# GIN pass of a graph network: another order of the work of ScalarE and VectorE within a pipeline step

### What is the reference?

```python
e = edge_attr @ W_edge + b_edge                    # 50000 x 128 @ 128 x 256
msg = relu(x[src] + e)
agg = segment_sum(msg, dst, num_segments=x.shape[0])
h = (1.0 + eps) * x + agg
h = relu(h @ W1 + b1) @ W2 + b2
mean, var = jnp.mean(h, axis=0), jnp.var(h, axis=0)  # over all nodes
```

### What was edited?

In a step ScalarE did h1, h2, h0, attributes, edge bias, messages. It now does messages, h0, attributes, edge bias, h1, h2. VectorE did h0, sum of edge and row, selections, low part of h1, low part of h0, statistics, low part of the messages. It now does selections, h0, sum of edge and row, then the low parts of messages, h0 and h1, then statistics. All waits and lags stay as they are. The diff shows moved blocks; those of unchanged text are cut to their first lines.

```diff
@@ ScalarE, step(at)
+                    if pair := at(5):
+                        act.wait_ge(rows_added, pair.done())
...
+                        nc.scalar.activation(msg_hi[:, half, blocks], raw[:, b, 0:pair.new], ACT.Relu).then_inc(msg_rounded, 1)
+                    if pair := at(8):
+                        act.wait_ge(h0_done, pair.done())
...
+                        nc.scalar.copy(h0t_hi[:, b], h0[:, b]).then_inc(h0_rounded, 1)
+                    if pair := at(2):
+                        act.wait_ge(loaded[pair.place], pair.group_landed(2))
+                        if pair.has(2):
+                            act.wait_ge(edge_done, pair.before(2))
+                        nc.scalar.copy(attr_hi[:, b, 0:pair.new * P], ...).then_inc(attr_rounded, 1)
+                    if pair := at(2):
+                        if pair.has(2):
+                            act.wait_ge(rows_added, pair.before(2))
+                        nc.scalar.copy(edge_ps[:, b, 0:pair.new], c["b_edge"]...).then_inc(biased, 1)
                     if pair := at(10):
                         act.wait_ge(h1_done, pair.done())
...
                     if pair := at(12):
                         act.wait_ge(h2_done, pair.done())
...
                         last.then_inc(h2_ready, 1)
-                    if pair := at(8):      (h0t_hi)
-                    if pair := at(2):      (attr_hi)
-                    if pair := at(2):      (edge_ps)
-                    if pair := at(5):      (msg_hi)
@@ VectorE, step(at)
+                    if pair := at(5):
+                        if pair.has(2):
+                            dve.wait_ge(agg_done, pair.before(2))
+                        select_matrices(nc, c, pair, select[:, b]).then_inc(select_done, 1)
                     if pair := at(7):      (h0)
                     if pair := at(4):      (raw)
-                    if pair := at(5):      (select_matrices)
+                    if pair := at(5):
+                        dve.wait_ge(msg_rounded, pair.done())
+                        nc.vector.scalar_tensor_tensor(out=msg_lo...).then_inc(msg_split, 1)
+                    if pair := at(8):
+                        dve.wait_ge(h0_rounded, pair.done())
...
+                        nc.vector.tensor_tensor(h0t_lo...).then_inc(h0_split, 1)
                     if pair := at(10):     (h1t_lo)
-                    if pair := at(8):      (h0t_lo)
                     if pair := at(13):     (bn_stats)
-                    if pair := at(5):      (msg_lo)
```

More of the change, by code:

```diff
@@ L977, in step @@
                 def step(at):
+                    if pair := at(5):
+                        b = pair.slot % 2
+                        act.wait_ge(rows_added, pair.done())
+                        half, blocks = pair.quad_slot % 2, slice(*pair.blocks)
+                        if pair.has(pair.block_life):
+                            act.wait_ge(agg_done, pair.before(pair.block_life))
+                        nc.scalar.activation(msg_hi[:, half, blocks], raw[:, b, 0:pair.new], ACT.Relu).then_inc(msg_rounded, 1)
+                    if pair := at(8):
+                        b = pair.slot % 2
+                        act.wait_ge(h0_done, pair.done())
+                        if pair.has(2):
+                            act.wait_ge(h1_done, pair.before(2))
+                        nc.scalar.copy(h0t_hi[:, b], h0[:, b]).then_inc(h0_rounded, 1)
+                    if pair := at(2):
+                        b = pair.slot % 2
+                        act.wait_ge(loaded[pair.place], pair.group_landed(2))
+                        if pair.has(2):
+                            act.wait_ge(edge_done, pair.before(2))
+                        nc.scalar.copy(attr_hi[:, b, 0:pair.new * P], attr[:, pair.place, 0:pair.new * P]).then_inc(attr_rounded, 1)
+                    if pair := at(2):
+                        b = pair.slot % 2
+                        if pair.has(2):
+                            act.wait_ge(rows_added, pair.before(2))
+                        nc.scalar.copy(edge_ps[:, b, 0:pair.new], c["b_edge"][:].rearrange("p (o d) -> p o d", o=1)
+                                       .broadcast_to([P, pair.new, D])).then_inc(biased, 1)
                     if pair := at(10):
@@ L998, in step @@
                         last.then_inc(h2_ready, 1)
[L999 to L1023, removed]
                 pipeline(act, step)
@@ L1064, in step @@
                 def step(at):
+                    if pair := at(5):
+                        b, s = pair.slot % 2, pair.slot
+                        if pair.has(2):
+                            dve.wait_ge(agg_done, pair.before(2))
+                        select_matrices(nc, c, pair, select[:, b]).then_inc(select_done, 1)
                     if pair := at(7):
@@ L1083, in step @@
                     if pair := at(5):
-                        b, s = pair.slot % 2, pair.slot
+                        b = pair.slot % 2
+                        half, blocks = pair.quad_slot % 2, slice(*pair.blocks)
+                        dve.wait_ge(msg_rounded, pair.done())
+                        nc.vector.scalar_tensor_tensor(out=msg_lo[:, half, blocks], in0=raw[:, b, 0:pair.new],
+                                                       scalar=0.0, in1=msg_hi[:, half, blocks].bitcast(F32), op0=ALU.max, op1=ALU.subtract)\
+                            .then_inc(msg_split, 1)
+                    if pair := at(8):
+                        b = pair.slot % 2
+                        dve.wait_ge(h0_rounded, pair.done())
                         if pair.has(2):
-                            dve.wait_ge(agg_done, pair.before(2))
-                        select_matrices(nc, c, pair, select[:, b]).then_inc(select_done, 1)
+                            dve.wait_ge(h1_done, pair.before(2))
+                        nc.vector.tensor_tensor(h0t_lo[:, b], h0[:, b], h0t_hi[:, b].bitcast(F32),
+                                                ALU.subtract).then_inc(h0_split, 1)
                     if pair := at(10):
@@ L1094, in step @@
                             .then_inc(h1_split, 1)
[L1095 to L1101, removed]
                     if pair := at(13):
@@ L1108, in step @@
                         last.then_inc(stats_done, 1)
[L1109 to L1116, removed]
                 pipeline(dve, step, begin)
```

### What does the profiler show before the change?

The page is one execution under the profiler, slowest core; times in us unless marked ns, Lnnn a source line. Parts: engine busy times, 40 slices in busy tenths (PEclk is TensorE's granted clock), DMA queues, the critical chain, the costliest instruction groups (busy, mean ns, idle before and its releaser), DMA issues. The chain is left out here.

```text
span 3891.3 us, 91900 instructions
## 1 busy us (share of the span) xinstructions
PE 3273.9 (84%) x25918; PEld 3185.6 (82%) x25918; DVE 2948.1 (76%) x8173; ACT 2982.2 (77%) x6203; POOL 2597.6 (67%) x2663
## 2 busy tenths in 40 slices
PE   2898989999999544444999999799999979999997
PEld 2898888988899544434999999799999979999997
DVE  4888888888888677775666666466666658888887
ACT  1767776767767488785888878588888859999999
POOL 4666666666665266664777777577777757777773
PEclk7999999999999755556999999899999989999999
DMA  3555555555554399996777777577777769999996
GB/s 99 150 156 149 150 153 156 152 150 151 154 154 136 109 346 346 346 343 219 236 237 239 237 236 235 169 238 234 239 236 238 237 195 296 300 300 300 297 297 212
DMA packets 729629, 858.88 MB, mean 221 GB/s; under 512 B 136335, under 2 KB 616234, under 8 KB 729520
## 3 DMA queue, kind: packets, MB, share of 16 engines
q1 hardware_dynamic: 632218, 652.14, 52.0%
q0 software_dynamic: 94080, 205.08, 18.9%
q10 hardware_dynamic: 3222, 0.43, 0.1%
HBM read 639.00 MB, written 257.52 MB: 230 GB/s over the span
## 5 line engine op out<-in xcount | busy, mean ns | idle before, releaser
L488 POOL DMA_INDIRECT rows<-x_in,node_i x490 | 555.0, 1133 | 163.4 <-issue 124.6
L488 POOL DMA_INDIRECT rows<-gb_scratch,node_i x490 | 502.6, 1026 | 199.3 <-issue 133.1
L488 POOL DMA_INDIRECT rows<-x_scratch,node_i x490 | 502.0, 1024 | 188.7 <-issue 131.0
L488 POOL DMA_INDIRECT rows<-ga_scratch,node_i x490 | 501.5, 1023 | 177.3 <-issue 130.7
L504 DVE TENSOR_SCALAR gcn_select<-iota,place 128x256 fp32r<-128x256 f32 (+2 forms) x980 | 365.8, 373 | 241.7 <-ACT gcn_rows_hi L1487 240.3
L520 PE MATMUL gcn_agg_ps<-gcn_select,gcn_rows_hi 128*128 128x256 f32 (+2 forms) x1960 | 502.7, 290 | 17.9 <-DVE gcn_rows_lo L1458 17.9
L534 PE MATMUL gcn_h_ps<-g_hi,gcn_agg_hi 128*128 128x256 f32 x1568 | 457.2, 292 | 66.2 <-ACT gcn_h_ps L1473 64.3
L520 PE MATMUL gcn_agg_ps<-gcn_select,gcn_rows_lo 128*128 128x256 f32 (+2 forms) x1960 | 484.4, 288 | 0.0
L534 PE MATMUL gcn_h_ps<-g_lo,gcn_agg_hi 128*128 128x256 f32 x1568 | 444.7, 284 | 0.0
L534 PE MATMUL gcn_h_ps<-g_hi,gcn_agg_lo 128*128 128x256 f32 x1568 | 444.1, 283 | 0.0
L986 ACT ACTIVATE h1t_hi<-h1t_ps,b_sb 128x256 fp32r<-128x256 f32 x392 | 164.8, 471 | 358.6 <-issue 283.6
(11 more groups left out here) (197 smaller groups left out, 12462.6 us busy)
## 6 DMA issues: line engine op xcount, KB each, us to landing
own<-x_t_in SPq DMA_DIRECT2D x196, 256.0 KB, 2.6
h_scratch<-h2t SPq DMA_DIRECT2D x196, 256.0 KB, 2.3
h2t_in<-h_scratch SPq DMA_DIRECT2D x98, 512.0 KB, 5.4
x_sb<-x_in SPq DMA_DIRECT2D x98, 512.0 KB, 6.9
x_scratch<-x SPq DMA_DIRECT2D x98, 512.0 KB, 5.6
gcn_own<-x_scratch SPq DMA_DIRECT2D x98, 512.0 KB
ga_scratch<-gcn_h SPq DMA_DIRECT2D x98, 512.0 KB, 3.3
gcn_own<-ga_scratch SPq DMA_DIRECT2D x98, 512.0 KB
```

What stands on the lines that cost most here:

```text
L488: pool.indirect_dma_start(out=c["rows"][0:n, slot, b], out_offset=None, in_=source[:, :], in_offset=bass.IndirectOffsetOnAxis(ap=c["node"] ...
```

### What were the times without the change?

| | |
|---|---|
| time, median of 3 | 3898.47 us (3897.8 to 3899.45) |
| profiled execution, own time | 3893.05 us |
| its span | 3891.3 us |
| busy, whole span | PE 84%, DVE 76%, ACT 77%, POOL 67% |
| busy from 300 to 500 us (200 us) | PE 180.07, DVE 177.71, ACT 141.58, POOL 133.58 us; PEclk 0.97 |
| PE idle before L565 (aggregate), released by DVE msg_lo, 300 to 1200 us | 84.8 us, 72 times |

### What was predicted before the run?

In the GIN pass no engine is full and the order of work binds; the new loop's terms summed to 6.1 us a step against 6.25, over 196 pairs 29 us less: 3,869 us expected, between 3,835 and 3,918.

### Faster or slower?

Run time stayed within half a per cent, up by 0.4%.

The kernel after takes 3909.74 us (median of 14), the kernel before 3896.38 us in the same comparison: ratio 1.004, interval 1.0028 to 1.0051. By the ratio it is 0.4% slower, about 16 us, where 0.75% faster was forecast.

What follows compares the result with a forecast made beforehand.

Steps and rivals of the forecast that it cites:

- The loop: GIN pass, new order: raw sum, bias copy, h1, h1 low part, statistics, selections, h0, raw sum; 6.1 us a step against 6.25.
- The terms: Per step of the new order: bias and h1 2.2 us, h1 low part 0.6, statistics 0.66, h0, sum and selections mean 2.26.
- a crossing between the engines: New order, from VectorE's raw sum to ScalarE's bias copy: one crossing per step, estimated at 0.15 us.
- The step that failed: VectorE's low parts of messages and h0 run while ScalarE is still busy, and should absorb GpSimd's collision; no cost added.
- The rival: GpSimd's attribute subtraction holds up VectorE's h0 and raw sum, 1.2 us every second step: 3,950 us; chance of slower 0.23.
- The first step of the forecast: GIN pass: messages first cuts the loop of ScalarE's rounding, VectorE's low part and TensorE; TensorE gets some microseconds of slack.
- the old loop: Old order: ScalarE rounds messages last, VectorE's low part follows, then TensorE; late TensorE results return as late messages; 6.25 us each.

### Why was the prediction wrong?

- **Main cause.** The kernel after is 0.4% slower, 16 us, because its new order closes a loop of its own and GpSimd's subtraction falls on a link of that loop. It is a loop of mutual waits within one step: VectorE's raw sum releases ScalarE's bias copy, behind which stand the four h1 activations; these release VectorE's h1 low part, behind which stand statistics, selections, h0 and the next raw sum. It ran at 6.1 us a step in two steps of the trace, 6.3 in the mean with the table work, against 6.25 us before. With the bias copy alone moved behind h1 and h2 the kernel took 0.9703 of the time before, 131 us less than with the change as made, and VectorE was busy 866 of 900 us. That move alone turns the change from 0.4% slower to 3% faster. Only 44 of the 131 us can have come from a subtraction that no longer holds the h1 low part; the rest is the opened loop.
- **The loop was foreseen and rightly sized.** The prediction named it, put it at 6.1 us a step without any collision, and got 3,869 us. With GpSimd's subtraction cut to 32 columns the new order took 0.9927 of 3898.47 us, which is 3,870 us, at 6.06 us a step. The terms hold as well: from the start of the bias copy to the end of h1 the sum had 2.2 us, and the timeline has 2.30 and 2.09 us (808.56 to 810.86, 814.83 to 816.92). The 0.15 us put down for a crossing between the engines was an estimate that no row bears out: the bias copy starts 0.04 us behind the raw sum. It is too small to matter.
- **The step that failed** is that the low parts of messages and h0 "lie in ScalarE's shadow, and should absorb GpSimd's collision". Only about half of it stayed there: against the kernel with the cut subtraction the low parts of messages and h0 were longer by 0.21 us a step. The other half fell on the low part of h1, a link of the loop without slack: 884 ns in the mean instead of 692, 0.19 us a step or 38 us over 196 pairs; the cut showed 44 us. So the part on messages and h0 was absorbed, within some 9 us, and the part on h1 was paid. This term had been put at zero. It turns 28 us less into 16 us more.
- **The rival was half right.** The strongest way to slower, as the prediction had it, was that GpSimd's subtraction holds up h0 and the raw sum. One subtraction in two steps did run beside them, and cost nothing (0.73 and 0.68 us, as ever). The other held a piece 3 us earlier in the same loop, in about a third of the steps. The rival's price, 1.2 us every second step, was twice the 0.58 us seen. Its sum was off too: 0.6 us a step on top of 6.1 is 6.7 us and about 3,980 us, not 6.5 us and 3,950 us.
- **What the old order lost.** The same cut took 90 us from the old order, where the collision sat on the message low part (1444 instead of 687 ns in every second step, 74 us over the pass) and TensorE waited for it. Added up: the collision costs 44 instead of 90 us, which gives 46; the new loop costs 62 more than the old order without collisions; sum 16 us slower. What the forecast left out of the comparison is that the old order without its collision needs less time than the new loop without its own. By the intervals, and since the cut also shifts GpSimd's gathers, each of the two parts is good to some 10 us only; the sum is measured.
- **The first step of the forecast held, its profit did not.** The forecast said that messages first cuts the old loop and gives TensorE some microseconds of slack. ScalarE's wait ahead of h1 fell from 261.3 to 8.8 us in 900. The time came back as 142.3 us of ScalarE waiting for the raw sum and 119.8 us of VectorE waiting for h1. TensorE's 84.8 us of waiting for the low part of messages went, and 78.8 us of waiting for ScalarE's h1 came.
- **Both halves belong together.** ScalarE's new order alone took 1.019 of the time before, VectorE's alone 1.029: each closes a longer loop through the same bias copy.

### What carries over to other kernels?

When the work within a pipeline step is put in another order, follow every wait on a result of the same step: a piece whose wait ends late (here the bias copy) belongs behind the pieces that another engine needs soon, not ahead of them. A collision is free only if the piece that it falls on has slack, so place it by its start time on the timeline of the new order. A loop is tested by lengthening one link and by moving one out; the first can pay less than its length if it shifts a collision.

### What did the runs show of the hardware?

- GpSimd's subtraction of two SBUF tiles held VectorE's pieces with two SBUF inputs: the low part of h1 (h1t_lo) took 1.27 for 0.69 us, and in the kernel before that of messages (msg_lo) 1.84 for 0.69 us. It did not hold those with an operand in PSUM: h0 took 741 ns in the mean beside the full subtraction and 740 beside the cut one, the three-block raw sum 953 and 948 ns. The Trainium skill, GPSIMD Engine Reference, section 8 (Key points), says that GpSimd shares its SBUF interfaces with VectorE, with contention for instructions "in a 2-port perf mode or with two SBUF inputs". By that rule the rows agree: h0 and the raw sum each read one tile from SBUF and one from PSUM. The selections read one tile, in SBUF, and were held as well: with ScalarE's new order alone, where the subtraction met them, the 256-wide ones took 588 ns in the mean, against 347 in the kernel after. Whether the other half of the rule is at work there no run isolated.
- The one that started first in the trace was not always the one that ran first, as far as GpSimd's recorded times, which are rough, can tell. In the kernel before msg_lo started at 842.23 us, the subtraction at 842.50 us, and still msg_lo ended 0.56 us behind the subtraction, as h1t_lo did in the kernel after. The other way round, the two-block subtraction at 845.85 us took 1.99 us beside the low parts of h1 and h0, which kept their 0.68 us; in the kernel after it took 0.74 us at 813.76.
- TensorE's granted clock fell to half at times. In the kernel before TensorE stood idle for 1.56 us ahead of 806.55, and the stretch 808 to 811 us ran at 0.50, the 1.2 GHz level; it was 1.00, the 2.4 GHz level, ahead of the gap. The rows are length, busy time of PE, PEld, DVE, ACT, POOL, then the clock:

```profile
804.00:808.00 4.00, 2.44 (x21) 2.24 (x20) 3.68 (x6) 3.52 (x10) 1.92 (x2) 1.00 0.22 72
808.00:811.00 3.00, 3.00 (x16) 3.00 (x15) 3.00 (x8) 1.45 (x3) 2.59 (x2) 0.50 0.73 240
```

  Mean clock from 300 to 1200 us was 0.97 in the kernels before and after, and 1.00 in the old order with GpSimd's subtraction cut. This may be a part of why that cut gave 90 us where the shorter low part accounts for 74; no run isolated it.
